# Carrying the first network's last norm into the second network's first instance, and splitting the second network's weights inside the last instance

## The chip, the cores and the metric

One core of one Trainium2 chip. The metric is the device time of one execution in microseconds (us); lower is better. Busy times, spans and timelines come from one profiled execution.

## What is computed

Two graph networks over 128 graphs of 64 nodes with 384 features, each with a residual and a norm around it, all in fp32:

```python
def _layernorm(x, axis=-1, eps=1e-05):
    m = jnp.mean(x, axis=axis, keepdims=True)
    v = jnp.var(x, axis=axis, keepdims=True)
    return (x - m) / jnp.sqrt(v + eps)
x = _layernorm(x + _L0_gnn_ref(x, adj, ...), axis=-1)
x = _layernorm(x + _L1_gnn_ref(x, adj, ...), axis=-1)
```

Each network has two layers. In network 0 a layer makes masked scores from two projections of the rows, an exponential weighting of a third projection, a norm with gain and bias, and a relu. In network 1 the scores are `softmax(h h^T)` times the adjacency; entries above the diagonal weight one projection, those below it another, the diagonal a third; norm and relu follow.

## The kernel before

**Tiling.** The 8192 rows are cut into 16 groups of 512 rows (4 tiles of 128 rows, two graphs to a tile). A step takes a pair of groups, so there are 8 steps; a step has four instances k = 0 to 3: layer 0 of group 0 and 1, then layer 1 of group 0 and 1. `network0` (line 120) runs its 8 steps and stores rows into the array `x1` in DRAM; `network1` (line 804) reads `x1` and writes `out`. Each product is formed of three matmuls of a high and a low half (`TERMS`), so each weight and each operand is split: ScalarE copies it into a reduced format (the high half), and VectorE or POOL (GpSimd) subtracts that from the original (the low half).

**Engines and order.** Each network is one block in which every engine has its own program, written out by hand: `body(it)` for a step, unrolled for the first and the last, a loop for those between. Engines meet only through semaphores. At the end of a block all engines wait for one another before the next block begins. TensorE fills a ring of six PSUM banks; VectorE drains them (`drained` counts this), and TensorE's `start` waits until a bank's last user is drained. The results of an instance (statistics, power, factors, scaling, on layer 1 also residual and final norm) are made during the next instance.

**End of network 0.** After `body(STEPS - 1, last=True)` the last group's statistics (line 674), the variance's power on POOL (`deviation`, 555), `factors` (695, 696), `scale` (703), `residual` (715, adding the input `X[1]`), `final_statistics` (728 to 734), POOL's `final_deviation` (559), `minus_mean` (739) and ScalarE's `normalise` (449) follow one another, and then SP stores the group (229). The weights of network 1 (`core.next_mats`, six of 128x1152) are loaded into four buffers `raw`; SP (line 214) waits on `next_w_lo` for a free one before it fetches the fifth and sixth. `NEXT_MATS` splits weights 0 and 1 at the end of instance 2, weight 2 at the end of instance 3, and weights 3 to 5 after all else: high halves on ScalarE (408), low halves on VectorE (610).

**Start of network 1.** SP's list is, in order: adjacency of group 1 (898), XB of group 1 (908: the same rows in 32x32 blocks, for turning them on VectorE, four transfers of 192 KB), ten constants (919, each spread over the partitions), X of group 1 (902), a wait for network 0's stores, then the loop over steps, whose first entry is XB of step 1. X and adjacency of group 0 are already there (291). TensorE turns X of group 0 (1039), makes score parts (971), waits for ScalarE's copy of the low product, completes the scores (980, 983), and only then starts the loop, which projects (999), turns E (991), projects on, and combines (1011). VectorE splits x (1445), takes the maxima (1290), waits for all constants (`c_in`) and for both groups' stores, and then enters `body(0, first=True)`: `add_bias` (1303), `turn_x` (1276), `mask_exp` (1312), maxima again, `sums` (1328 to 1336).

A steady instance 0 of either network already holds what ends the instance before it; in the first one of network 1 nothing came before, and those calls were left out:

```python
                    if k == 0 and not first:
                        normalise(it - 1, 1)
```

**End of network 1.** The same chain once more (1342, 1347, 1359, 1372, 1384 to 1395), with the norm of the last group on ScalarE (1110) and the last store (912).

Of the kernel before, what the change touches and what calls it, by code (L numbers as in the profile page):

```python
# [18 lines left out]
GT = 4  # L19
# [100 lines left out]
def network0(nc, core, x, x_t, adj, adj_t, w_left, w_right, w_lin_t, b_lin, ln_a, ln_b, out):  # L120
# [28 lines left out]
    with ctx:  # L149
# [54 lines left out]
        NEXT_MATS = (range(0, 2), range(2, 3), range(3, len(core.next_mats)))  # L204
# [4 lines left out]
        def _(sp):  # L209
# [83 lines left out]
            store(STEPS - 1, 1)  # L293
# [102 lines left out]
        def _(act):  # L396
# [55 lines left out]
            def body(it, first=False, last=False):  # L452
                for k in range(INST):
                    l, g = divmod(k, PAIR)
                    nl, ng = following(k)
                    split_n(it, l, g, range(0, KC))
                    if not nl and not (k and last):
                        for c in range(KC):
                            split_x(it + (k == INST - 1), ng, c)
                    if k < PAIR and not first:  # L460
                        normalise(it - 1, k)
                    split_n(it, l, g, range(KC, 2 * KC))
                    split_h(it, l, g, 0)
                    split_h(it, l, g, 1)
                    exps(it, l, g)
                    split_h(it, l, g, 2)
                    if nl:
                        split_t(it, nl, ng)
                    split_p(it, l, g)
                    split_h(it, l, g, 3)  # L470
                    if k == 0 and first:
                        for m in range(HEAD_MATS, len(mats)):
                            for c in range(KC):
                                split_weight(m, c)
                    if last and k >= PAIR:
                        for i in NEXT_MATS[k - PAIR]:
                            next_weight(i)
# [11 lines left out]
            for g in range(PAIR):  # L489
                normalise(STEPS - 1, g)  # L490
            for i in NEXT_MATS[PAIR]:
                next_weight(i)

        @block.gpsimd
        def _(pool):
# [9 lines left out]
            pool.memset(as_f32(HL[0][:, :, D:HLW]), 1.0).then_inc(hl_lo, SLOTS)  # L505

# [78 lines left out]

# [8 lines left out]
            final_deviation(STEPS - 1, 1)  # L594
# [6 lines left out]
        def _(dve):  # L601
# [5 lines left out]
            def next_weight(i):  # L607
                _, l, m = core.next_mats[i]
                dve.wait_ge(core.next_w_hi, i + 1)
                dve.tensor_tensor(W[l][m][1][:, :, :], raw[i % len(raw)][:, :, :],  # L610
                                  as_f32(W[l][m][0][:, :, :]), ALU.subtract).then_inc(core.next_w_lo, 1)
# [129 lines left out]
            def body(it, first=False, last=False):  # L741
                count[0] = V_STATISTICS + V_FINISH + V_RESIDUAL if first else 0
                for k in range(INST):
# [25 lines left out]
                    add_bias(it, l, g, 1)  # L769
                    mask_scores(it, l, g)  # L770
# [10 lines left out]
                    if last and k >= PAIR:  # L781
                        for i in NEXT_MATS[k - PAIR]:
                            next_weight(i)
# [13 lines left out]
            ended = scale(LAYERS - 1, 1, range(GT))  # L797
            residual(STEPS, STEPS - 1, 1, ended)
            final_statistics(STEPS, STEPS - 1, 1, ended)
            minus_mean(STEPS - 1, 1)  # L800
            for i in NEXT_MATS[PAIR]:
                next_weight(i)

def network1(nc, core, x, adj_t, b_upper, b_self, b_lower, ln_w, ln_b, out):
# [27 lines left out]
    with ctx:  # L832
# [62 lines left out]
        def _(sp):  # L895
# [14 lines left out]
            def store(step, g):  # L910
                sp.wait_ge(o_out, step * PAIR + g + 1)
                sp.dma_start(og[step * PAIR + g], O[g][:, :, :]).then_inc(stored[g], 16)
# [3 lines left out]
            for l in range(LAYERS):  # L916
                for dst, src in ((bias[:, l, UPPER], b_upper), (bias[:, l, LOWER], b_lower), (bias[:, l, SELF], b_self),
                                 (gain[:, l], ln_w), (beta[:, l], ln_b)):
                    sp.dma_start(dst, src[l].partition_broadcast(P)).then_inc(c_in, 16)
            load_x(0, 1)  # L920
            for g in range(PAIR):
                sp.wait_ge(core.stored[g], core.all_stored)
            with sp.Fori(0, STEPS - 1, 1) as it:
# [5 lines left out]
                sp.wait_ge(xt_made, (it * PAIR + 3) * KC)  # L929
                load_xb(it + 1, 1)  # L930
# [3 lines left out]
                sp.wait_ge(x_free[1], it + 1)  # L934
# [8 lines left out]
        def _(pe):  # L943
# [71 lines left out]
            def body(it, last=False):  # L1015
                for k in range(INST):
# [4 lines left out]
                    turn(it, l, g)  # L1021
                    project(it, l, g, 0, (LOWER, SELF))
# [18 lines left out]
            pe.wait_ge(identr_made, 1)  # L1041
            pe.wait_ge(cross_made, 1)
# [8 lines left out]
        def _(act):  # L1051
# [54 lines left out]
            def normalise(it, g):  # L1106

                act.wait_ge(nb_ready, it * PAIR + (g + 1))
# [4 lines left out]
            def body(it, first=False, last=False):  # L1113
                for k in range(INST):
# [20 lines left out]
                    if k == 0 and not first:  # L1135
# [11 lines left out]
            normalise(STEPS - 1, 1)  # L1147

        @block.gpsimd
        def _(pool):  # L1150
# [50 lines left out]
            def final_deviation(it, g):  # L1201
                pool.wait_ge(var2_ready, it * PAIR + (g + 1))
                pool.tensor_tensor(RS[g][:, :], VE[:, :], mhalf[:, :], ALU.pow).then_inc(rs_ready, 1)

            def body(it, first=False, last=False):
                for k in range(INST):
# [12 lines left out]
                    if k == 0 and not first:  # L1219
# [22 lines left out]
        def _(dve):  # L1242
            dve.memset(scratch[:, 0:1], 0.0).then_inc(drained, CREDIT + jobs.ahead)
            for g in range(PAIR):
                dve.memset(scratch[:, 2 + g:3 + g], 0.0).then_inc(stored[g], 16)
# [3 lines left out]
            dve.memset(scratch[:, 8:9], 0.0).then_inc(v_done, V_RESIDUAL + 1)  # L1249
# [3 lines left out]
            count = [0]  # L1253
# [112 lines left out]
            def residual(now, it, g, tiles, s):  # L1366

                if 0 in tiles:
                    dve.wait_ge(x_in[g], (it + 1) * 16)
                for t in tiles:  # L1370
                    own(now, s[t])
# [6 lines left out]
            def final_statistics(now, it, g, s):  # L1378
                for t in range(GT):
                    if t == GT - 1:  # L1380
                        dve.wait_ge(x_free[g], it + 1)
# [4 lines left out]
                dve.tensor_scalar(scratch[:, 10 + g:11 + g], FC[:, 0:1], 0.0, None, ALU.mult)  # L1386
# [5 lines left out]
            def minus_mean(it, g):  # L1392

                dve.wait_ge(rs_ready, it * PAIR + (g + 1))
                dve.scalar_tensor_tensor(NB[g][:, :], MV2[:, :, 0], -1.0, RS[g][:, :], ALU.mult, ALU.mult).then_inc(nb_ready, 1)

            def body(it, first=False, last=False):
                count[0] = V_RESIDUAL + 1 if first else 0
                for k in range(INST):
# [23 lines left out]
                    if ended:  # L1423
# [9 lines left out]
                    if ended:  # L1433
                        residual(it, before, pg, range(GT - 1, GT), ended)
# [13 lines left out]
            for g in range(PAIR):  # L1448
                dve.wait_ge(core.stored[g], core.all_stored)
# [10 lines left out]
            minus_mean(STEPS - 1, 1)  # L1460

# [37 lines left out]
```

## Time and profile before

| | before |
|---|---|
| median of 3 runs | 1734.5 us (1734.22 to 1734.54) |
| profiled execution, time | 1733.08 us |
| its span, first to last instruction | 1731.3 us |
| TensorE (PE) busy | 1674.5 us, 97% |
| VectorE (DVE) busy | 1310.5 us, 76% |
| ScalarE (ACT) busy | 726.3 us, 42% |
| GpSimd (POOL) busy | 923.3 us, 53% |
| mean granted TensorE clock | 0.988 of full |

How to read the rows further down: L999 is line 999 of the kernel. PE is a matmul, PEld a weight load, SPq a DMA issued by SP. `out<-in` gives the tensors (n_ for those of a network, core_ for shared ones), then partitions x elements and type. In a timeline a row has the start in us, the time it takes (of all its xN instructions), engine, line, operation; in brackets the idle time of the engine before it and what ended that. A mean busy PE is not PE at its peak, and idle time of an engine off the path costs nothing.

### The profile page before, as it was taken

How to read it: one execution, taken by the hardware profiler on the slowest of the kernel's cores; microseconds unless marked ns; L12 is line 12 of the kernel's file. 1: busy time of each engine (PE TensorE's matmuls, PEld its weight loads, DVE VectorE, ACT ScalarE, POOL GpSimd, SP SyncE). 2: the span in 40 equal slices, each digit the busy share in tenths (PEclk: the TensorE clock that was granted, in tenths of full speed). 3: DMA queues.
4: the chain of work that ended last, by engine and by line, in shares of the span. 5: the costliest groups of instructions: out<-in, count | busy, mean ns of one | idle time of the engine just before them, and what ended most of it. 6: DMA issues, size and time to landing. Idle time of an engine off the chain costs nothing.

```text
span 1731.3 us, 31264 instructions
## 1 busy us (share of the span) xinstructions
PE 1674.5 (97%) x9758; PEld 1593.5 (92%) x9758; DVE 1310.5 (76%) x3063; ACT 726.3 (42%) x1658; POOL 923.3 (53%) x961
## 2 busy tenths in 40 slices
PE   8999999999999999999499999999999999999994
PEld 7999999999999998999399999999999999999994
DVE  5676776767677587677667888888889888888866
ACT  5333343334334333343334444544544454454442
POOL 5354444535435353542355757657566575656743
PEclk9999999999999999999799999999999999999997
DMA  9012120211202021110231130311303013130201
GB/s 273 3 60 62 40 82 3 76 42 54 67 19 95 10 76 42 40 61 28 79 85 20 37 79 19 79 18 55 61 18 88 8 55 61 36 79 3 71 1 37
DMA packets 167282, 91.86 MB, mean 53 GB/s; under 512 B 121664, under 2 KB 161088, under 8 KB 167232
## 3 DMA queue, kind: packets, MB, share of 16 engines
q1 hardware_dynamic: 167232, 91.25, 18.9%
q8 instruction: 25, 0.41, 0.1%
q14 instruction: 25, 0.20, 0.0%
HBM read 66.06 MB, written 25.17 MB: 53 GB/s over the span
## 4 chain that ended last, share of the span: by engine, by line
PE 30%; DVE 7%; issue 6%; POOL 4%; ACT 2%; SPq 1%; DMA 0%; DVEq 0%; POOLq 0%; ACTq 0%
PE core_bank L999 21%; PE core_bank L1011 6%; POOL n_hl L1181 2%; DVE core_o L1347 2%; PE core_u L971 1%; PE core_bank L957 1%; DVE n_hb L1303 1%; POOL n_ht L1175 1%; DVE core_o L1329 1%; DVE core_o L1359 1%; ACT n_hs L1091 1%; DVE n_hs L1303 1%; PE core_u L991 1%; POOL n_p L1194 1%; PE core_u L980 1%
## 5 line engine op out<-in xcount | busy, mean ns | idle before, releaser
L999 PE MATMUL core_bank<-core_w,n_ht 128*128 128x384 f32 x3456 | 617.5, 336 | 1.2 <-DVE n_hb L1303 1.2
L999 PEld LDWEIGHTS core_bank<-core_w,n_ht 128*128 128x128 f32 x3456 | 598.3, 188 | 1.5 <-DVE n_hb L1303 1.5
L333 PE MATMUL core_bank<-n_ht,core_w 128*128 128x512 f32 x1728 | 404.6, 390 | 2.2 <-DVE core_w L605 2.2
L333 PEld LDWEIGHTS core_bank<-n_ht,core_w 128*128 128x128 f32 x1728 | 323.1, 188 | 67.9 <-POOL n_ht L513 2.5
L1181 POOL TENSOR_TENSOR n_hl<-n_hb,n_hl 128x384 fp32r<-128x384 f32 x256 | 271.8, 1082 | 76.7 <-ACT n_hl L1098 76.7
L551 POOL TENSOR_TENSOR n_hl<-n_hb,n_hl 128x384 fp32r<-128x384 f32 x128 | 119.6, 945 | 207.5 <-ACT n_hl L443 207.5
L356 PE MATMUL core_bank<-core_w,n_ht 128*128 128x384 f32 x1152 | 215.4, 337 | 0.0
L1098 ACT ACTIVATE n_hl<-n_hb 128x384 fp32r<-128x384 f32 x256 | 128.2, 521 | 205.8 <-DVE n_hb L1303 204.0
L646 DVE TENSOR_TENSOR n_n<-core_bank,n_n 128x512 fp32r<-128x512 f32 x192 | 131.6, 687 | 106.5 <-ACT n_n L427 105.2
L427 ACT ACTIVATE n_n<-core_bank 128x512 fp32r<-128x512 f32 x192 | 114.2, 596 | 229.2 <-PE core_bank L333 229.2
L356 PEld LDWEIGHTS core_bank<-core_w,n_ht 128*128 128x128 f32 x1152 | 200.1, 188 | 2.5
L1303 DVE TENSOR_TENSOR n_hb<-core_bank,n_bias 128x384 f32<-128x384 f32 x256 | 135.9, 548 | 49.0 <-PE core_bank L999 37.7
L1011 PE MATMUL core_bank<-n_hl,n_p 128*128 128x386 f32 x768 | 147.6, 341 | 0.7 <-POOL n_p L1194 0.7
L346 PE MATMUL core_u<-n_n,n_ht 128*128 128x256 f32 x1152 | 143.1, 283 | 0.3 <-DVE n_n L646 0.3
L346 PEld LDWEIGHTS core_u<-n_n,n_ht 128*128 128x128 f32 x1152 | 141.8, 191 | 0.6 <-DVE n_n L646 0.6
L443 ACT ACTIVATE n_hl<-n_hb 128x384 fp32r<-128x384 f32 x128 | 66.4, 526 | 165.7 <-DVE n_hb L663 165.7
L1011 PEld LDWEIGHTS core_bank<-n_hl,n_p 128*128 128x128 f32 x768 | 132.7, 189 | 0.9 <-issue 0.9
L1194 POOL TENSOR_TENSOR n_p<-n_em,n_p 128x1024 fp32r<-128x1024 f32 x32 | 77.2, 2411 | 67.0 <-ACT n_p L1104 67.0
L1091 ACT ACTIVATE n_hs<-core_o,n_nm 128x384 f32<-128x384 f32 x128 | 77.3, 605 | 84.5 <-DVE n_nm L1332 84.5
L555 POOL TENSOR_TENSOR n_sd<-n_mv,n_half 128x4 f32<-128x4 f32 x32 | 32.4, 1014 | 136.8 <-DVE n_mv L679 136.8
L656 DVE TENSOR_TENSOR n_um<-core_u,n_sm 128x512 f32<-128x512 f32 x64 | 44.3, 692 | 74.5 <-PE core_u L346 73.3
L1347 DVE SCALAR_TENSOR_TENSOR core_o<-core_o,n_nm,n_gain 128x384 f32<-128x384 f32 x128 | 98.4, 810 | 0.0
(122 smaller groups left out, 2305.8 us busy)
## 6 DMA issues: line engine op xcount, KB each, us to landing
n_f<-in_x_t SPq DMA_DIRECT2D x48, 256.0 KB, 4.4
core_x<-in_x SPq DMA_DIRECT2D x16, 768.0 KB, 4.5
x<-core_o SPq DMA_DIRECT2D x16, 768.0 KB, 3.8
core_x<-x SPq DMA_DIRECT2D x16, 768.0 KB, 4.5
out<-core_o SPq DMA_DIRECT2D x16, 768.0 KB, 3.6
n_xb<-x SPq DMA_DIRECT2D x60, 192.0 KB, 3.8
core_a<-in_adj SPq DMA_DIRECT2D x32, 64.0 KB, 3.0
n_at<-in_adj_t SPq DMA_DIRECT2D x32, 64.0 KB, 2.9
```

Source lines behind the costliest of these rows:

```text
L333: last = pe.matmul(ps[:, :], lhsT=W[l][side][a][:, k, c * P:(c + 1) * P], rhs=HT[g][b][:, k, :], start=(k == 0 and j == 0), stop=(k == KC ...
L346: last = pe.matmul(ubank[k][:, t * 2 * P:(t + 1) * 2 * P], lhsT=HT[g][a][:, c, cols], rhs=N[b][:, c, :, cols], start=(c == 0 and j == 0), ...
L356: last = pe.matmul(ps[:, 0:D], lhsT=HT[g][a][:, c, t * P:(t + 1) * P], rhs=W[l][2][b][:, c, :], start=(c == 0 and j == 0), stop=(c == KC - ...
L427: act.activation(N[0][:, i % KC, i // KC, :], bank[jobs.bank_of[name]][:, :], ACT.Copy).then_inc(n_hi, 1)
L551: pool.tensor_tensor(HL[1][:, t, 0:D], HB[:, t % SLOTS, :], as_f32(HL[0][:, t, 0:D]), ALU.subtract).then_inc(hl_lo, 1)
L646: dve.tensor_tensor(N[1][:, i % KC, i // KC, :], ps[:, :], as_f32(N[0][:, i % KC, i // KC, :]), ALU.subtract).then_inc(drained, 1 + absent)
L999: last = pe.matmul(ps[:, 0:D], lhsT=HT[g][:, a, c, t * P:(t + 1) * P], rhs=W[l][m][b][:, c, :], start=(c == 0 and j == 0), stop=(c == KC - ...
L1011: last = pe.matmul(ps[:, 0:HLW], lhsT=PR[a][:, side, t, :], rhs=HL[b][:, side, t, :], start=(side == UPPER and j == 0), stop=(side == LOWE ...
L1098: act.activation(HL[0][:, m, t, 0:D], HB[:, (2 * t + m) % SLOTS, :], ACT.Copy).then_inc(hl_hi, 1)
L1181: pool.tensor_tensor(HL[1][:, m, t, 0:D], HB[:, (2 * t + m) % SLOTS, :], as_f32(HL[0][:, m, t, 0:D]), ALU.subtract).then_inc(hl_lo, 1)
L1303: dve.tensor_tensor(dst, ps[:, 0:D], bias[:, l, m], ALU.add).then_inc(drained, 1)
L1347: ins = dve.scalar_tensor_tensor(O[g][:, t, :], O[g][:, t, :], NM[:, t:t + 1], gain[:, l, :], ALU.add, ALU.mult)
```

## The change

Three things are done.

1. **Weights.** `NEXT_MATS` goes. At the end of instances 2 and 3 ScalarE makes high halves 0, 1 and 4, 5, and POOL (no longer VectorE) the low halves, which alone count in `next_w_lo` now. In instance 3, between the second and third tile's bias, ScalarE makes high halves 2 and 3, ahead of the exponentials, and VectorE their low halves, ahead of `mask_scores`.
2. **The last norm of network 0.** Network 0 ends with VectorE's `scale` of the last group. Network 1 does the residual before its first maxima, and final statistics, power, mean and norm inside its first instance 0, where a steady one has them. Counters of network 1 (`nb_ready`, `rs_ready`, `var2_ready`, `o_out`, `x_free[1]`, `stored[1]`) therefore stand one higher. SP loads X of group 1 only after the residual, and stores the carried group once `o_out` is 1, ahead of its loop.
3. **Order and end of network 1.** TensorE unrolls its first step and there projects once before it completes the scores, twice more before it turns E. The very last norm goes from ScalarE to VectorE, as four `tensor_scalar`.

The diff, cut:

```diff
@@ network0, SP
             store(STEPS - 1, 0)
-            store(STEPS - 1, 1)
@@ network0, ScalarE body
                     split_h(it, l, g, 1)
+                    if last and k == INST - 1:
+                        next_weight(2)
+                        next_weight(3)
                     exps(it, l, g)
...
                     if last and k >= PAIR:
-                        for i in NEXT_MATS[k - PAIR]:
-                            next_weight(i)
+                        next_weight(4 * (k - PAIR))
+                        next_weight(4 * (k - PAIR) + 1)
...
-            for g in range(PAIR):
-                normalise(STEPS - 1, g)
-            for i in NEXT_MATS[PAIR]:
-                next_weight(i)
+            normalise(STEPS - 1, 0)
@@ network0, POOL
+            def next_weight(i):
+                _, l, m = core.next_mats[i]
+                pool.wait_ge(core.next_w_hi, i + 1)
+                pool.tensor_tensor(W[l][m][1][:, :, :], raw[i % len(raw)][:, :, :],
+                                   as_f32(W[l][m][0][:, :, :]), ALU.subtract).then_inc(core.next_w_lo, 1)
...
                     split_h(it, l, g, 3)
+                    if last and k >= PAIR:
+                        next_weight(4 * (k - PAIR))
+                        next_weight(4 * (k - PAIR) + 1)
...
             deviation(STEPS - 1, LAYERS - 1, PAIR - 1)
-            final_deviation(STEPS - 1, 1)
@@ network0, VectorE
                     add_bias(it, l, g, 1)
+                    if last and k == INST - 1:
+                        next_weight(2)
+                        next_weight(3)
                     mask_scores(it, l, g)
...
-            ended = scale(LAYERS - 1, 1, range(GT))
-            residual(STEPS, STEPS - 1, 1, ended)
-            final_statistics(STEPS, STEPS - 1, 1, ended)
-            minus_mean(STEPS - 1, 1)
-            for i in NEXT_MATS[PAIR]:
-                next_weight(i)
+            scale(LAYERS - 1, 1, range(GT))
+            dve.wait_ge(x_in[1], STEPS * 16)
@@ network1, SP
+            sp.wait_ge(x_free[1], 1)
             load_x(0, 1)
             for g in range(PAIR):
-                sp.wait_ge(core.stored[g], core.all_stored)
+                sp.wait_ge(core.stored[g], core.all_stored - g * 16)
+            sp.wait_ge(o_out, 1)
+            sp.dma_start(xg[GROUPS - 1], O[1][:, :, :]).then_inc(stored[1], 16)
             with sp.Fori(0, STEPS - 1, 1) as it:
@@ network1, TensorE
                     project(it, l, g, 0, (UPPER,))
-                    turn(it, l, g)
-                    project(it, l, g, 0, (LOWER, SELF))
+                    if first and k == 0:
+                        pe.wait_ge(identr_made, 1)
+                        pe.wait_ge(cross_made, 1)
+                        scores(0, 0, 0)
+                        project(it, l, g, 0, (LOWER, SELF))
+                        turn(it, l, g)
+                    else:
+                        turn(it, l, g)
+                        project(it, l, g, 0, (LOWER, SELF))
...
             score_parts(0, 0, 0)
-            scores(0, 0, 0)
-            pe.wait_ge(made, 1)
-            with pe.Fori(0, STEPS - 1, 1) as it:
+            body(0, first=True)
+            with pe.Fori(1, STEPS - 1, 1) as it:
@@ network1, ScalarE (POOL's final_deviation alike)
-                    if k == 0 and not first:
+                    if k == 0:
                         normalise(it - 1, 1)
...
-            normalise(STEPS - 1, 1)
@@ network1, VectorE
+            carried = {}
+            residual(0, -1, 1, range(GT), carried)
             maxima(0, 0, 0)
             dve.wait_ge(c_in, 16 * 5 * LAYERS)
-            for g in range(PAIR):
-                dve.wait_ge(core.stored[g], core.all_stored)
+            dve.wait_ge(core.stored[0], core.all_stored)
             body(0, first=True)
...
             minus_mean(STEPS - 1, 1)
+            dve.wait_ge(nb_ready, STEPS * PAIR + 1)
+            dve.wait_ge(o_out, STEPS * PAIR)
+            for t in range(GT):
+                ins = dve.tensor_scalar(O[1][:, t, :], O[1][:, t, :], RS[1][:, t:t + 1], NB[1][:, t:t + 1], ALU.mult, ALU.add)
+            ins.then_inc(o_out, 1)
```

In `body` of VectorE the first instance hands `carried` to `final_statistics` and `minus_mean`; these calls are those of a steady instance.

## Rows read from the trace of the kernel before

**Rows 1.** Busy time of each engine in three stretches, with granted clock and DMA share

```profile
840.00:850.00 10.00, 0.00 (x0) 0.00 (x0) 7.68 (x23) 1.01 (x2) 1.62 (x2) 0.50 0.14 50
...
862.00:863.00 1.00, 0.44 (x3) 0.23 (x2) 0.00 (x0) 0.51 (x2) 0.00 (x0) 0.96 1.09 171
...
1000.00:1108.00 108.00, 107.95 (x659) 107.03 (x658) 92.01 (x218) 50.28 (x130) 69.30 (x63) 1.00 0.19 46
```

**Rows 2.** Timeline of the end of network 0, all engines

```profile
834.27 0.76 PE L367 MATMUL core_bank<-n_hl,n_p 128*128 128x386 f32 x3 [0.26 <-POOL n_hl L551]
...
835.63 1.02 DVE L674 BATCH_NORM_STATS2 n_st<-core_bank 128x6 f32<-128x384 f32 x2
...
839.60 1.01 POOL L555 TENSOR_TENSOR n_sd<-n_mv,n_half 128x4 f32<-128x4 f32 x1 [5.47 <-DVE n_mv L679]
...
841.06 2.21 DVE L703 SCALAR_TENSOR_TENSOR core_o<-core_o,n_fc,n_beta 128x384 f32<-128x384 f32 x4
...
852.57 3.90 DVE L610 TENSOR_TENSOR core_w<-n_raw,core_w 128x1152 fp32r<-128x1152 f32 x3 [3.62 <-ACT core_w L408]
...
856.76 1.27 SPq L898 DMA_DIRECT2D core_a<-in_adj_t  x2
```

**Rows 3.** Timeline of the start of network 1, all engines

```profile
857.11 2.82 PE L1039 MATMUL core_bank<-core_ident,core_x 128*128 128x128 f32 x12 [22.08 <-DVE n_scratch L1250]
...
864.24 0.69 DVE L1290 TENSOR_REDUCE n_mx<-core_u 128x4 f32<-128x512 f32 x1 [2.94 <-PE core_u L983]
...
867.21 8.05 PE L999 MATMUL core_bank<-core_w,n_ht 128*128 128x384 f32 x45
...
875.84 1.02 DVE L1303 TENSOR_TENSOR n_hb<-core_bank,n_bias 128x384 f32<-128x384 f32 x2 [10.71 <-DMA n_beta<-in_L_gnn_ln_b]
...
876.45 9.64 PE L999 MATMUL core_bank<-core_w,n_ht 128*128 128x384 f32 x54 [1.20 <-DVE n_hb L1303]
...
887.99 3.60 POOL L1181 TENSOR_TENSOR n_hl<-n_hb,n_hl 128x384 fp32r<-128x384 f32 x4
...
890.25 0.69 DVE L1290 TENSOR_REDUCE n_mx<-core_u 128x4 f32<-128x512 f32 x1 [3.56 <-PE core_u L983]
...
897.35 0.92 ACT L1098 ACTIVATE n_hl<-n_hb 128x384 fp32r<-128x384 f32 x2
...
914.48 1.89 DVE L1276 STREAM_TRANSPOSE n_xt<-n_xb 128x512 f32<-128x512 f32 x3
```

**Rows 4.** Durations (ns, min/median/max) of one tile's or one line's instructions

```profile
L408 ACT ACTIVATE core_w<-n_raw x6: 1146/1150/1154, 806.7 to 853.5; 128x1152 fp32r<-128x1152 f32 x6
...
L610 DVE TENSOR_TENSOR core_w<-n_raw,core_w x6: 1352/1356/1359, 807.9 to 855.1; 128x1152 fp32r<-128x1152 f32 x6
...
L1194 POOL TENSOR_TENSOR n_p<-n_em,n_p x32: 2372/2404/2490, 885.6 to 1698.7; 128x1024 fp32r<-128x1024 f32 x32
...
L1181 POOL TENSOR_TENSOR n_hl<-n_hb,n_hl x256: 853/1021/1340, 877.0 to 1703.9; 128x384 fp32r<-128x384 f32 x128
```

**Rows 5.** Timeline of the last two instances of network 0

```profile
816.48 1.02 POOL L555 TENSOR_TENSOR n_sd<-n_mv,n_half 128x4 f32<-128x4 f32 x1 [8.77 <-DVE n_mv L679]
...
824.21 0.99 ACT L443 ACTIVATE n_hl<-n_hb 128x384 fp32r<-128x384 f32 x2 [4.14 <-DVE n_hb L663]
...
826.93 0.69 DVE L656 TENSOR_TENSOR n_um<-core_u,n_sm 128x512 f32<-128x512 f32 x1 [1.40 <-PE core_u L346]
...
833.27 0.86 POOL L551 TENSOR_TENSOR n_hl<-n_hb,n_hl 128x384 fp32r<-128x384 f32 x1
```

**Rows 6.** DMA issues of the page: count, KB each, median us to landing

```profile
n_xb<-x SPq DMA_DIRECT2D x60, 192.0 KB, 3.8
```

**Rows 7.** Timeline of the end of network 1

```profile
1718.93 1.96 DVE L1372 SCALAR_TENSOR_TENSOR core_o<-core_o,core_x 128x384 f32<-128x384 f32 x4
...
1723.25 0.17 DVE L1390 TENSOR_SCALAR n_ve<-n_mv 128x4 f32<-128x4 f32 x1
...
1724.74 2.50 ACT L1110 ACTIVATE core_o<-core_o,n_nb,n_rs 128x384 f32<-128x384 f32 x4 [7.88 <-DVE n_nb L1395]
```

More of the change, by code:

```diff
@@ L203, in network0 @@
         WARM = 18
-        NEXT_MATS = (range(0, 2), range(2, 3), range(3, len(core.next_mats)))
         block = ctx.enter_context(nc.Block())
@@ L780, in body @@
                                 split_weight(m, c)
-                    if last and k >= PAIR:
-                        for i in NEXT_MATS[k - PAIR]:
-                            next_weight(i)
                 assert count[0] == V_STEPS, (count[0], V_STEPS)
@@ L910, in store @@
             def store(step, g):
-                sp.wait_ge(o_out, step * PAIR + g + 1)
+                sp.wait_ge(o_out, step * PAIR + g + 2)
                 sp.dma_start(og[step * PAIR + g], O[g][:, :, :]).then_inc(stored[g], 16)
@@ L929, in _ @@
                 sp.wait_ge(xt_made, (it * PAIR + 3) * KC)
+                sp.wait_ge(stored[1], it * 16 + 16)
                 load_xb(it + 1, 1)
@@ L933, in _ @@
                 store(it, 0)
-                sp.wait_ge(x_free[1], it + 1)
+                sp.wait_ge(x_free[1], it + 2)
                 load_x(it + 1, 1)
@@ L1013, in combine, with body @@
                     last.then_inc(bank_full, 1)
-            def body(it, last=False):
+            def body(it, first=False, last=False):
                 for k in range(INST):
@@ L1218, in body @@
                         split_x(it + 1, k - PAIR)
-                    if k == 0 and not first:
+                    if k == 0:
                         final_deviation(it - 1, 1)
@@ L1252, in _ @@
             dve.memset(as_f32(HLO[NODES:P, :, 0:NODES]), CROSS).then_inc(cross_made, 1)
-            count = [0]
+            count = [GT + 1]
             def step(ins):
@@ L1366, in residual @@
             def residual(now, it, g, tiles, s):
-                if 0 in tiles:
+                carried = isinstance(it, int) and it < 0
+                if 0 in tiles and not carried:
                     dve.wait_ge(x_in[g], (it + 1) * 16)
                 for t in tiles:
-                    own(now, s[t])
+                    if not carried:
+                        own(now, s[t])
                     ins = dve.scalar_tensor_tensor(O[g][:, t, :], O[g][:, t, :], 0.0, X[g][:, t, :], ALU.max, ALU.add)
@@ L1380, in final_statistics @@
                     if t == GT - 1:
[L1381 removed]
+                        dve.wait_ge(x_free[g], it + 1 + g)
                     else:
@@ L1385, in final_statistics @@
                 own(now, s[GT - 1])
-                dve.tensor_scalar(scratch[:, 10 + g:11 + g], FC[:, 0:1], 0.0, None, ALU.mult)
+                dve.tensor_scalar(scratch[:, 10 + g:11 + g], gain[:, 0, 0:1], 0.0, None, ALU.mult)
                 for t in range(GT):
@@ L1392, in minus_mean @@
             def minus_mean(it, g):
-                dve.wait_ge(rs_ready, it * PAIR + (g + 1))
+                dve.wait_ge(rs_ready, it * PAIR + (g + 2))
                 dve.scalar_tensor_tensor(NB[g][:, :], MV2[:, :, 0], -1.0, RS[g][:, :], ALU.mult, ALU.mult).then_inc(nb_ready, 1)
             def body(it, first=False, last=False):
-                count[0] = V_RESIDUAL + 1 if first else 0
+                if not first:
+                    count[0] = 0
                 for k in range(INST):
@@ L1422, in body @@
                     mask_exp(it, l, g)
-                    if ended:
+                    if not some:
+                        ended.update(carried)
+                    elif ended:
                         residual(it, before, pg, range(GT - 1), ended)
@@ L1433, in body @@
                     if ended:
-                        residual(it, before, pg, range(GT - 1, GT), ended)
+                        if some:
+                            residual(it, before, pg, range(GT - 1, GT), ended)
                         final_statistics(it, before, 1 - g, ended)
```

14 lines of the change are left out of this document (5 added, 9 removed).

## The prediction

> **What bounds the kernel now.** I read the busy time by stretches first, then the timeline around the border between the two networks, then the prices of single operations. In a steady step TensorE is busy for 107.95 of 108 us [rows 1]. There no other engine's work is on the path, so the change, which leaves the steady steps as they are, can win or lose only at the border and at the very end. At the border TensorE idles: the last matmul of network 0 starts its group at 834.27 and ends at 835.03, the first of network 1 starts at 857.11, 22.08 us later [rows 2, 3]. What fills the gap is one chain on VectorE: statistics of the last instance from 835.63, a power on POOL at 839.60, the scaling to 843.27, then residual, final statistics, the norm and three weight splits, the last ending at 852.57 + 3.90 = 856.47 [rows 2]. 0.29 us later, at 856.76, all engines start network 1: the border is a barrier, and VectorE is the last to reach it [rows 2]. Behind the border there is a second bound: VectorE adds no bias before the last constant has landed, at 875.84, that is 19.1 us after the start; TensorE has filled its six banks (54 matmuls) at 867.21 + 8.05 = 875.26 and waits 1.20 us for the first bias [rows 3].
>
> **Last but one instance.** The low halves of next weights 0 and 1 go from VectorE to POOL. No row shows POOL on 1152 columns. The nearest is 1024 columns in 2.40 us [rows 4], which scales to 2.70; three times 384 columns at 1.34, the slowest seen, is 4.02, the upper bound [rows 4]. Below it, I bound by what VectorE takes, 1.36 [rows 4]. I take 2.70: same operation, nearest size. POOL's next work, the power at 816.48, came after 8.77 us of idleness [rows 5]; two splits from 807.8 on, where that begins, last until 813.2, so 3.3 us are left and this is hidden; if each took 4.0, it would end at 815.8, still in time. SP waits for these halves before it fetches weights 4 and 5, some 2.5 to 4 us later than before; they are needed at 835. VectorE's 2.6 us saved there bring nothing, as TensorE is full there.
>
> **Last instance.** Weights 2 and 3 are now split before the scores are masked. ScalarE ends its two row splits at 824.21 + 0.99 = 825.20 [rows 5]; high half 2 takes 1.15 [rows 4], to 826.35. VectorE waits for it, then takes 1.36 twice, to 829.1. Behind that wait stand both maskings; two of 0.69 end at 830.4, where they ended at 826.93 + 0.69 = 827.62 [rows 5]: 2.8 us late. Waiting for them is POOL's chain (adding and masking scores, the split of P, the power, the last row split), which ended at 833.27 + 0.86 = 834.13 [rows 5] and now ends at 836.9. The bias of the fourth tile, behind the same wait on VectorE, is late by less than that. TensorE's last group follows the row split and ends at 837.8 instead of 835.03. VectorE's statistics wait for the mean of group 0, so for POOL's power, and start near 836.3 (before: 835.63, [rows 2]); only 0.7 us of the delay counts, because VectorE formerly spent the time at this point waiting and splitting weight 2. The variance is ready 3.97 us after that start [rows 2]: 840.3.
> Now the queue: POOL has taken weights 4 and 5 in front of the power. They start at 836.9 and last 5.4 us, to 842.3. The power takes 1.01, to 843.3; the factors 0.45, the scaling 2.21 [rows 2], to 846.0; the barrier 0.29: **network 1 starts at 846.3 instead of 856.76, 10.4 us sooner.** Most of that is the 13.2 us between 843.27 and 856.47 that leave the chain; 2.8 us are given back, 0.7 for the masks and 2.1 for POOL's queue. Were POOL free in time, the power would start at 840.3 and the gain be 12.5; at 4.02 per split it would be 7.8. ScalarE's norm of group 0 now follows high halves 4 and 5 (1.15 each [rows 4]); it runs while VectorE makes the statistics, so it stays ahead of the barrier.
> The Trainium skill, SBUF — State Buffer, speaks against the move to POOL: VectorE and GpSimd share a port pair, an exclusive lock that an operation of VectorE with two SBUF inputs takes for its whole length. The rows agree so far that POOL's 384 column operation varies from 0.85 to 1.34 us [rows 4]; by this rule the sum would lie towards the 7.8.
>
> **Start of network 1.** Four residual operations on VectorE (1.96 together, [rows 7]) stand in front of the first maxima. VectorE was idle for 2.94 us just there, and for 10.71 us ahead of the first bias [rows 3], so the four fit in. TensorE now projects before the scores are complete and no longer idles while they are made ready. That saves nothing: its six banks are full earlier, and the 1.20 us stall grows. The path is SP's list of transfers, which starts at the barrier and ends with the constants. The x load of group 1 stays behind them; its new wait is met long before SP comes to it. So the 19.1 us go along with the start: 0 us. TensorE's clock is at its lower level, 0.50, while it idles and at 0.96 in the slice from 862 [rows 1], some 5 us after it starts again; the idle time of 9 instead of 22 us changes at most these 5 us, and they too are covered by the constants.
> In the first instance final statistics (at the end they take from 1720.89 to 1723.42, 2.5 us [rows 7]) fall into 3.56 us in which VectorE waits ahead of the maxima [rows 3]. The mean then waits for POOL, whose row splits end at 887.99 + 3.60 = 891.59, plus a power of 1.01: 892.6, some 1.1 us later than VectorE would go on. Behind it are the sums and with them the release of banks; a steady step carries the same wait in the same place and still has TensorE at 107.95 of 108 [rows 1]. 0 us.
>
> **End.** The last norm goes from ScalarE, 2.50 us, to four operations on VectorE. No row has one of this kind at 384 columns. From above: 1.96 for four two-tensor operations of this size; from below: 0.17 each for 4 columns, 0.7 [rows 7]. I take 1.96, the nearest in size: 0.5 us gained, and keep 1.8 as the other end.
> The Trainium skill, VectorE: DVE Perf Modes, the perf-mode tier table, says that an fp32 tensor_scalar within SBUF runs at twice the rate of an operation with two tensors; by its cycle table four would take some 1.0 us (an estimate), the gain be 1.5 and the time 1722.6. No row here shows that mode.
>
> **Sum.** 10.4 + 0.5 = 10.9 us. The profiled execution took 1733.1 (span 1731.3), so 1722.2 on its scale; the median of the runs is 1734.5, 1.4 above it, which gives **1723.6**.
>
> **Rivals.**
> VectorE paces the border, POOL is not in its way (its splits done early, or quick): gain 12.5 at the border, 0.5 to 1.8 at the end, 1720.2 to 1721.5. For it: only 2.1 us separate the cases. Against: POOL would have to take 1.7 us or less for each. 0.17.
> POOL is blocked or slow: 4.0 us per split, or the delay of the masks costs more than I have: gain 7.8 + 0.5, 1726.2. For it: the spread of 0.85 to 1.34. 0.15.
> Start of network 1 eats the gain: the constants land at nearly the old moment, since transfers and not SP's list are the limit, or another engine holds the barrier: within 3 us of before, 1732 to 1735. Against: nothing else is in flight, then as now. 0.05.
> Slower: SP now waits for the carried norm before it fetches the rows (XB) of step 1. On the old clock ScalarE comes to its next instance at 897.35 [rows 3]; with 1.1 of delay and 2.50 for the norm, this is done at 901. Store and XB, one after the other at XB's 3.8 us [rows 6], land by 908.7; VectorE turns them at 914.48 [rows 3]. 5.8 us in hand. If the norm slipped by an instance (27 us, a quarter of a step), XB would land 21.2 us late, less the 10.9: 10.3 us slower, 1744.8. It decides from a landing after 925.4 on the old clock. 0.04.
> The forecast has 0.59.
>
> **How the numbers follow.** The range takes in the forecast and the first two rivals and a little on either side for what I placed by hand (1 us): 1719.5 to 1727.5; what is left out has a chance near 0.12. A measurement of this kernel can tell 0.2%, 3.5 us. Faster by more: 0.92; within: 0.04; slower: 0.04.
>
> **What the changed profile would show.** TensorE's gap at the border about 9 us instead of 22.1, from 837.8 to 846.7; network 1 starting at 846.3; POOL's two splits of 1152 columns in front of its power; the first bias 19.1 us after the start, with a stall of TensorE of some 2.7 us before it; later groups all shifted alike. It would be wrong if VectorE is not last at the barrier, if the constants land at another distance from it, or if TensorE shows idleness in instances 1 and 2 of network 1.

## The result and the profile after

The changed kernel takes 1724.58 us in the median of 5 runs (1723.51 to 1725.59), the kernel before 1734.5 (5 runs): ratio 0.9941, 95% interval 0.9926 to 0.9955. 9.9 us were gained where 10.9 were forecast; 1724.58 lies in the range of the prediction.

The end of network 0 in the profile after, timeline, to be held against [rows 2] and [rows 5]:

```profile
827.95 2.84 DVE L616 TENSOR_TENSOR core_w<-n_raw,core_w 128x1152 fp32r<-128x1152 f32 x2 [1.65 <-ACT core_w L406]
...
836.05 3.89 PE L365 MATMUL core_bank<-n_hl,n_p 128*128 128x386 f32 x12 [4.38 <-DVE n_hb L669]
...
838.40 1.01 DVE L680 BATCH_NORM_STATS2 n_st<-core_bank 128x6 f32<-128x384 f32 x2
838.41 5.23 POOL L508 TENSOR_TENSOR core_w<-n_raw,core_w 128x1152 fp32r<-128x1152 f32 x2
...
843.58 1.02 POOL L559 TENSOR_TENSOR n_sd<-n_mv,n_half 128x4 f32<-128x4 f32 x1
...
845.04 2.21 DVE L709 SCALAR_TENSOR_TENSOR core_o<-core_o,n_fc,n_beta 128x384 f32<-128x384 f32 x4
...
847.54 1.27 SPq L900 DMA_DIRECT2D core_a<-in_adj_t  x2
```

POOL's power at 843.58 has no bracket: POOL was not idle, it came straight from its two splits. Network 1 starts at 847.54 instead of 856.76, 9.2 us sooner. But this execution was already late at its own beginning, in code that both kernels share. TensorE's first group of 18 projections, in the profile of before and of after:

```profile
20.97 3.31 PE L356 MATMUL core_bank<-core_w,n_ht 128*128 128x384 f32 x18
```

```profile
22.64 3.31 PE L354 MATMUL core_bank<-core_w,n_ht 128*128 128x384 f32 x18
```

From these rows on the same distance stays between them through network 0: counted from them, the scores of its last instance begin at 801.4 in every profile of this document, within 0.1 us. Counted so, the border, which is the start of network 1, came at 835.8 and comes at 824.9: **10.9 us sooner, where the prediction had 10.4.** All border times below are counted so; the text calls it "with the start-up taken out".

The start of network 1 after, against [rows 3]:

```profile
847.87 2.82 PE L1052 MATMUL core_bank<-core_ident,core_x 128*128 128x128 f32 x12 [7.92 <-DVE n_scratch L1258]
...
866.08 1.02 DVE L1311 TENSOR_TENSOR n_hb<-core_bank,n_bias 128x384 f32<-128x384 f32 x2 [9.54 <-DMA n_beta<-in_L_gnn_ln_b]
...
866.70 11.20 PE L1005 MATMUL core_bank<-core_w,n_ht 128*128 128x384 f32 x54 [2.77 <-DVE n_hb L1311]
...
882.81 0.16 DVE L1405 SCALAR_TENSOR_TENSOR n_nb<-n_mv,n_rs 128x4 f32<-128x4 f32 x1 [0.80 <-POOL n_rs L1212]
...
891.95 4.89 SPq L910 DMA_DIRECT2D n_xb<-x  x4
...
905.33 1.89 DVE L1284 STREAM_TRANSPOSE n_xt<-n_xb 128x512 f32<-128x512 f32 x3
```

The gap of TensorE is 7.9 us instead of 22.1. The first bias comes 18.54 us after the start (before 19.08), and TensorE waits 2.77 us for it instead of 1.20. The same 54 matmuls that took 9.64 us [rows 3] now take 11.20. The clock says why (busy time by stretches, after; the third number from the end is the granted clock):

```profile
866.00:868.00 2.00, 1.30 (x5) 1.31 (x6) 1.92 (x4) 0.99 (x2) 0.72 (x1) 0.74 0.19 71
868.00:870.00 2.00, 2.00 (x8) 2.00 (x7) 2.00 (x5) 0.15 (x1) 1.25 (x2) 0.50 0.00 0
...
872.00:878.00 6.00, 6.00 (x38) 6.00 (x37) 3.20 (x7) 3.24 (x6) 6.00 (x5) 1.00 0.00 0
```

It fell to its lower level, 0.50, just behind the stall and came back near 870.3. How far the kernels are apart once network 1 runs steadily is read at POOL's first power of step 1, in the profile before and after:

```profile
1005.05 1.31 POOL L1199 TENSOR_TENSOR n_fc<-n_vv,n_mhalf 128x4 f32<-128x4 f32 x1 [2.93 <-DVE n_vv L1342]
```

```profile
995.98 1.32 POOL L1208 TENSOR_TENSOR n_fc<-n_vv,n_mhalf 128x4 f32<-128x4 f32 x1 [2.93 <-DVE n_vv L1350]
```

That is 9.07 us as they stand, and 10.7 us with the start-up taken out. The end, timeline:

```profile
1716.11 1.65 DVE L1479 TENSOR_SCALAR core_o<-core_o,n_rs,n_nb 128x384 f32<-128x384 f32 x4
```

The four operations take 1.65 us where ScalarE took 2.50 [rows 7]: 0.85 us gained.

### The profile page after: what moved, and what is told of

Read it like the earlier page. It is cut to its first block and busy times, and to the rows that moved or that the text cites. A ratio compares the mean times of both kernels' runs of the same rounds, so it can differ in the third digit from the quotient of the medians.

```text
span 1721.8 us, 31190 instructions
## 1 busy us (share of the span) xinstructions
PE 1680.1 (98%) x9758; PEld 1599.3 (93%) x9758; DVE 1307.8 (76%) x3062; ACT 723.4 (42%) x1654; POOL 933.5 (54%) x965
## 5 line engine op out<-in xcount | busy, mean ns | idle before, releaser
L1208 POOL TENSOR_TENSOR n_fc<-n_vv,n_mhalf 128x4 f32<-128x4 f32 x32 | 42.1, 1315 | 103.0 <-DVE n_vv L1350 103.0
```

## Experiments

Runs of one kernel spread over 1 to 4 us, so five of them do not tell differences of about 1 us; there the profile is read, of which each kernel has one. The experiments were timed in four sets on different chips, the kernel before again beside each set (medians 1734.34, 1734.39, 1734.41 and 1733.75); the changed kernel was not, so that a difference of medians to it is that much less sure. In this table border and first bias come from each profile: border from TensorE's first group of 18, bias from the start of network 1. "Stall" is TensorE's wait for the first bias, and the next column the time of the 54 projections behind it. "Ahead" is how much sooner than in the kernel before step 1 has its first power, with the start-up taken out. "Splits only" is made from the kernel before, all others from the changed kernel.

| kernel | median us | border | first bias | stall | next 54 matmuls | ahead |
|---|---|---|---|---|---|---|
| before | 1734.5 | 835.8 | 19.08 | 1.20 | 9.64 | 0 |
| changed | 1724.58 | 824.9 | 18.54 | 2.77 | 11.20 | 10.7 |
| order of before | 1722.35 | 824.9 | 18.76 | 0.70 | 9.63 | 11.4 |
| norm on ScalarE | 1724.36 | 824.9 | 18.58 | 2.99 | 11.13 | 10.9 |
| carry only | 1723.16 | 826.4 | 18.66 | 3.47 | 11.22 | 9.2 |
| splits only | 1734.52 | 833.6 | 20.44 | 2.91 | 12.42 | -1.0 |
| constants first | 1719.13 | 824.9 | 10.01 | none | | 16.0 |
| constants first, order of before | 1720.68 | 824.9 | 9.97 | none | | 13.2 |
| splits spread | 1721.25 | 824.6 | 16.73 | 1.25 | 9.65 | 13.7 |
| constants first, spread | 1718.28 | 824.7 | 9.85 | none | | 15.3 |
| the same, warm | 1717.52 | 824.7 | 10.25 | none | | 17.2 |
| warm | 1722.04 | 825.0 | 17.38 | 1.64 | 9.65 | 12.6 |
| X ahead of constants | 1723.41 | 824.9 | 19.21 | 1.13 | 9.65 | 10.8 |
| constants behind XB | 1725.2 | 824.9 | 20.57 | 2.49 | 9.66 | 9.5 |

### TensorE's order of before

```diff
-                    if first and k == 0:
-                        pe.wait_ge(identr_made, 1)
-                        pe.wait_ge(cross_made, 1)
-                        scores(0, 0, 0)
-                        project(it, l, g, 0, (LOWER, SELF))
-                        turn(it, l, g)
-                    else:
-                        turn(it, l, g)
-                        project(it, l, g, 0, (LOWER, SELF))
+                    turn(it, l, g)
+                    project(it, l, g, 0, (LOWER, SELF))
...
+            pe.wait_ge(identr_made, 1)
+            pe.wait_ge(cross_made, 1)
             score_parts(0, 0, 0)
+            scores(0, 0, 0)
             body(0, first=True)
```

> The changed kernel with TensorE's order of before at the start of network 1 (scores completed before the first projection, E turned after it). My theory: the constants set when VectorE drains the first bank, 18.5 to 19.1 us after the barrier, whatever TensorE does before it; the time stays within 1 us of the changed kernel (1724.6), and TensorE's stall for the first bias shrinks from 2.77 to about 1.2 us. Rival: the longer stall is what let the granted clock fall to 0.5 afterwards (54 matmuls in 11.20 us instead of 9.64); then without it the clock stays at 1.0 there and the kernel gains 0.6 to 1.5 us. Rival two: the new order does save its two waits; then this is 1.8 us slower.

The time is 1722.35 us, 2.2 us under the changed kernel, which is more than the 1 us expected. The second rival falls: the new order saves nothing. The first one holds: the stall is 0.70 us, the clock stays up, and the 54 matmuls take 9.63 us. By the profiles, with the start-up taken out, this is worth 0.65 us at the first power of step 1. The rest of the 2.2 us is not explained. What is shown is that the new order is not a gain here; that it is a small loss by the longer stall and the clock behind it fits this pair of profiles.

### The last norm on ScalarE

```diff
-            dve.wait_ge(nb_ready, STEPS * PAIR + 1)
-            dve.wait_ge(o_out, STEPS * PAIR)
-            for t in range(GT):
-                ins = dve.tensor_scalar(O[1][:, t, :], O[1][:, t, :], RS[1][:, t:t + 1], NB[1][:, t:t + 1], ALU.mult, ALU.add)
-            ins.then_inc(o_out, 1)
...
# network1, ScalarE
             body(STEPS - 1, last=True)
+            normalise(STEPS - 1, 1)
```

> The changed kernel with only the very last norm back on ScalarE. Theory: the four operations take 2.50 us instead of 1.65, the end comes 0.85 us later, 1725.4, all else alike. Rival: the store or its landing hides the difference, 0.

The time is 1724.36 us where 1725.4 was expected: no difference in the medians. In the profile the norm takes 2.50 us again, and from the mean at 1715.47 to the end of the span at 1722.2 it is 6.7 us, against 5.9 in the changed kernel. So the 0.85 us stands in the profile, the store does not hide it, and it is below what five runs tell.

### One half of the change at a time

Carry only, and splits only:

```diff
# network0, VectorE
             scale(LAYERS - 1, 1, range(GT))
+            for i in NEXT_MATS[PAIR]:
+                next_weight(i)
```

> The changed kernel with the weight splits where they were before (VectorE, weights 3 to 5 behind the last scaling). Theory: the masks are not late, the scaling ends at 843.3 on the clock of before, three low halves follow without waiting for ScalarE, 3.9 us, barrier at 847.5: 9.2 us sooner than before, against 10.9 for the whole change, so some 1.7 us slower than the changed kernel, 1726.3. Rival: without the carry and the splits both being off the tail nothing much is gained, since each alone leaves the other on it; then this gains under 5 us on the kernel of before.

The second cut is shown against the changed kernel as well; network 1 is that of before in it.

```diff
# network0, VectorE
-            scale(LAYERS - 1, 1, range(GT))
+            ended = scale(LAYERS - 1, 1, range(GT))
+            residual(STEPS, STEPS - 1, 1, ended)
+            final_statistics(STEPS, STEPS - 1, 1, ended)
+            minus_mean(STEPS - 1, 1)
```

> The kernel of before with only the weight splits moved as in the change; residual, final statistics and norm of the last group stay at the end of network 0, network 1 is that of before. Theory: the scaling ends at 846.0 (2.8 us later than before), 5.7 us to the mean, 2.5 us for ScalarE's norm, barrier at 854.5: 2.3 us sooner, 1732.2. Rival: the delay of the masks eats it all and it is 0 or slower.

The carry alone brings the border 9.4 us forward (9.2 expected) and gives 1723.16 where 1726.3 was expected: no slower than the whole change. The splits alone bring it 2.2 us forward (2.3 expected) and give 1734.52 where 1732.2 was expected: nothing. Their profile shows where the 2.2 us went, in SP's issues and TensorE:

```profile
854.83 0.39 SPq L228 DMA_DIRECT2D x<-core_o  x1
...
855.62 1.78 SPq L905 DMA_DIRECT2D core_a<-in_adj_t  x2
...
876.68 12.42 PE L1006 MATMUL core_bank<-core_w,n_ht 128*128 128x384 f32 x54 [2.91 <-DVE n_hb L1310]
```

The last group's store is issued just ahead of the border there and lands 3.7 us later, while network 1's list begins. The constants land 20.44 us after the start instead of 19.08, and the longer stall is followed by the low clock: 54 matmuls in 12.42 us. That the store is what delays the constants was not tested. The order of TensorE is that of before here, so the low clock is not bound to the new order. In the whole change no such store is in flight.

So all that the medians show of the gain is the carry. The profiles say more, with the start-up taken out, at the first power of step 1: the carry alone is 9.2 us ahead of the kernel before, the splits alone are 1.0 us behind it, and both together are 10.7 us ahead. On top of the carry the splits are worth 1.6 us there and 1.5 at the border, but the medians do not show it.

### The constants first

```diff
-            load_a(0, 1)
-            load_xb(0, 1)
             for l in range(LAYERS):
...
+            load_xb(0, 1)
+            load_a(0, 1)
```

> The changed kernel with one edit: at the start of network 1 SP issues the ten constants first, then XB and the adjacency of group 1. Theory: SP's list behind the barrier is what holds VectorE's first bias at 18.5 us after it, makes TensorE stall for 2.8 us and lets the clock fall; with the constants first the bias comes at 10 to 13 us, the stall goes, 54 matmuls take 9.6 us, and combine starts some 28 us after the barrier instead of 31.6: 3 to 4 us faster than the changed kernel, 1721. Rival: the transfers share one bandwidth, so XB now lands late and VectorE waits for it instead; then 0 to 1 us.

```profile
859.44 1.02 DVE L1311 TENSOR_TENSOR n_hb<-core_bank,n_bias 128x384 f32<-128x384 f32 x2 [1.58 <-DMA n_beta<-in_L_gnn_ln_b]
...
863.84 1.90 DVE L1284 STREAM_TRANSPOSE n_xt<-n_xb 128x512 f32<-128x512 f32 x3 [2.92 <-DMA n_xb<-x]
```

The time is 1719.13 us, 5.5 us under the changed kernel, more than the 3 to 4 expected; in the profiles it is 5.3 us at the first power of step 1. The bias comes 10.0 us after the start. XB is indeed late and VectorE waits 2.92 us for it, as the rival said, but TensorE is busy for the whole of the ten us from 860 to 870. The constants were the bound.

> As the one with the constants first, but with TensorE's order of before. Theory: once the constants no longer bound the start, TensorE's two waits (0.86 and 0.95 us) are on the path, so this is 1.8 us slower than the constants first with the new order, 1722.8; that would show that the reorder is worth its 1.8 us only behind another edit. Rival: the order never matters, difference 0.

The time is 1720.68 us: by the medians the order of before costs 1.6 us here, 1.8 expected, and the ranges of the two overlap. By the profiles it is 2.8 us at the first power of step 1. Its two waits of 0.86 and 0.95 us, 1.8 together, stand in the profile; the rest goes with the clock, which came back 3.6 us after the start of network 1 in the one and 5.5 in the other. That is not shown to come from the order: with the new order and the splits spread (below) it was 6.3. The reorder pays once the constants do not bound the start; with them as the bound it did not.

### The splits spread

```diff
# POOL, ahead of split_h(it, l, g, 0)
+                    if last and k == INST - 1:
+                        next_weight(2)
# VectorE, between the two maskings; ScalarE makes 2 to 4 before split_h(it, l, g, 0)
+                    if between and k == 0:
+                        next_weight(3)
# VectorE, behind the last add_bias
+                    if last and k == INST - 1:
+                        next_weight(4)
```

> The changed kernel with the splits of the last instance spread over idle times: ScalarE makes high halves 2 to 4 before the row splits, POOL low half 2 before its first row split and 5 ahead of the last power, VectorE low half 3 between the two maskings and 4 while it waits for POOL's power. Theory: the masks come as early as in the kernel before, the power no longer waits for POOL's splits, the barrier comes 2.3 us sooner and the time is 1722.3. Rival: the distance from barrier to constants grows or TensorE's stall takes it, 0 to 1 us.

```profile
821.78 2.68 POOL L510 TENSOR_TENSOR core_w<-n_raw,core_w 128x1152 fp32r<-128x1152 f32 x1 [3.70 <-ACT core_w L406]
822.33 3.95 DVE L729 SCALAR_TENSOR_TENSOR core_o<-core_o,core_x 128x384 f32<-128x384 f32 x4
...
842.26 1.01 POOL L561 TENSOR_TENSOR n_sd<-n_mv,n_half 128x4 f32<-128x4 f32 x1 [1.32 <-DVE n_mv L693]
```

The four residuals one by one (ns, min/median/max):

```profile
L729 DVE SCALAR_TENSOR_TENSOR core_o<-core_o,core_x x4: 544/546/2544, 822.3 to 825.7; 128x384 f32<-128x384 f32 x4
```

A miss in its mechanism. The power now waits for VectorE and no longer stands behind splits, but the border comes only 0.3 us sooner, not 2.3. While POOL splits weight 2, VectorE's four residuals, which have two inputs in SBUF, take 3.95 us instead of 1.96. They are not all slower: one takes 2.54 us, the others 0.54 to 0.55 as without the split, so that it is one wait; by the starts it is the first of them, which ends at 824.87, 0.4 us behind POOL's split (824.46). That split took 2.68 us, as elsewhere. POOL had been idle there, yet not for free. The 3.3 us between the medians come from elsewhere: in the profile the constants landed 16.73 us after the start, and the clock stayed up.

> Constants first and splits spread together. Theory: the two gains lie in different stretches and add, 3.5 + 2.3: 1718.7. Rival: they share a bound, and this is no faster than the better one of the two.

The time is 1718.28 us against 1719.13 for the constants first alone: within the spread; the border comes 0.2 us sooner. At the first power of step 1 the profile is 0.7 us behind that of the constants first alone, where the clock came back sooner. The two gains do not add, since the spreading has next to none.

### Keeping TensorE busy at the border

```diff
+            pe.wait_ge(u_masked, STEPS * INST * 2 + 2)
+            for _ in range(WARM):
+                pe.transpose(ubank[0][:, 0:P], ident[:, :], ident[:, :])
             combine(STEPS - 1, LAYERS - 1, PAIR - 1)
+            for _ in range(2 * WARM):
+                pe.transpose(ubank[0][:, 0:P], ident[:, :], ident[:, :])
```

It was run twice: on top of the constants first and the splits spread, and on the changed kernel alone ("warm").

> Constants first and splits spread, and TensorE turns a constant tile 18 times before its last combine and 36 times after it, into a bank that nobody reads. Theory: the clock stays at 1.0 through the border, the first transposes of network 1 take 1.5 us instead of 2.8 and the score parts 1.6 instead of 2.9; with no wait for constants behind them, up to 2 us of this reach the end: 1716.5. Rival: ScalarE's and VectorE's turn of x is the path there, 0 to 0.5 us.

```profile
848.37 1.53 PE L1064 MATMUL core_bank<-core_ident,core_x 128*128 128x128 f32 x12 [1.46 <-DVE n_scratch L1270]
```

The time is 1717.52 us, the lowest median of all. The first transposes take 1.53 us instead of 2.82. The 0.8 us between the medians are not resolved, but the profile is 1.9 us ahead of that without the turns at the first power of step 1, which is the size expected ("up to 2 us").

> The changed kernel with the same 18 and 36 turns of a constant tile and nothing else. Theory: whatever TensorE gains before the constants land it loses in its stall for the first bias, which grows from 2.8 to 4 us or more; 0 us, or up to 0.5 slower. Rival: the slow clock at the start of network 1 is on the path, then 1.5 to 2.5 us faster.

The time is 1722.04 us, 2.5 us under the changed kernel where 0 was expected; the ranges do not overlap, and the profile is 1.8 us ahead at the first power of step 1. The turns ended some 4.6 us before network 1's first transposes, and those ran at the low clock as before (2.82 us). What differs is behind: bias at 17.38, stall 1.64, clock up. The stall shrank where it was expected to grow. The expectation failed since it took the landing of the constants as fixed; whether the turns have a part in the earlier landing is not shown.

### Making the stall longer

```diff
             load_xb(0, 1)
+            sp.wait_ge(xb_in, XB_DMAS * 16)
+            sp.wait_ge(x_free[1], 1)
+            load_x(0, 1)
             for l in range(LAYERS):
```

Both with TensorE's order of before; the first without the wait on `xb_in`.

> The changed kernel with TensorE's order of before (stall 0.70 us there, clock kept at 1.0) and X of group 1 loaded ahead of the constants instead of behind them. Theory: the stall for the first bias, not the order, makes the clock fall: the constants land 1.5 to 3 us later, the stall is 2.5 us or more, the clock falls to 0.5 behind it and 54 matmuls take 11 us instead of 9.63; 2.5 to 4.5 us slower than with the old order alone, 1725.5. Rival: the clock fell for another reason; then the stall grows, but the 54 matmuls stay at 9.6 us.

> The changed kernel with TensorE's order of before, and SP waiting for XB to land before it issues X of group 1 and then the constants. Theory: the constants land 2.5 to 4 us later than the 18.8 us of the old order alone, TensorE stalls 3 to 5 us for the first bias, the clock falls behind that stall although the order is the old one, 54 matmuls take 11 us or more instead of 9.63; 1722.4 + 3 + 1 = 1726.5. Rival: the order of TensorE's work made the clock fall; then they stay at 9.6 us, 1725.5.

Both miss; they are held against the order of before, 1722.35 us. The first takes 1723.41 (1725.5 expected) and changes the landing by 0.45 us. X moves beside the constants either way: in the changed kernel it is issued at 859.74, behind the last of them, and lands 8.3 us later, after theirs at 866.1. The second takes 1725.2 (1726.5 expected). It delays the landing by 1.8 us, TensorE stalls 2.49 us, and the clock still stays up, with 9.66 us for the 54 matmuls. By the profiles it is 1.9 us behind at the first power of step 1: it costs what it delays. So that the length of the stall alone makes the clock fall is not shown. Over the ten profiles with a stall the two go together: up to 2.49 us the 54 matmuls took 9.63 to 9.66, from 2.77 on 11.1 to 12.4, under either order. What else decides it is open.

## Why the prediction was right, point by point

- **What bounds, and the barrier.** Right. VectorE was last at the border, the gap went, and later instances moved along.
- **Last but one instance, hidden.** Right: POOL's two splits took 5.32 us (forecast 5.4), and 3.26 us of idleness were left before the power (forecast 3.3). 1152 columns on POOL take 2.66 us; 2.70 was scaled from 1024 columns.
- **Last instance.** Right within half a us. The masks end 2.7 us late (2.8). POOL's splits push the power back, as worked out. TensorE's last combine was not foreseen well: it waited 4.38 us for a bias of VectorE, its clock fell to 0.50 at 836.2, right behind that wait, and its 12 matmuls took 3.89 us in one go. The group ends at 838.3 on the clock of before, where 837.8 was forecast. VectorE's statistics start 0.4 us later than forecast, and POOL covers that. In the sum the border is 10.9 us sooner against 10.4.
- **The port rule against the move to POOL** (the Trainium skill, SBUF — State Buffer, Who interferes with whom). In the change the moved splits took 2.63 to 2.68 us each, and the sum did not go towards 7.8: VectorE's large operations beside them have an input in PSUM. In the experiment that put one beside the residual, with two inputs in SBUF, one operation of VectorE took 2.54 us instead of 0.55. There the trace agrees with the rule, by which the second to begin waits: POOL's split had begun first (821.78 against 822.33), and VectorE waited. The prediction had priced the rule as a slower POOL only.
- **Start of network 1, 0 us.** The step that is off. Its mechanism was right: constants as the bound, a longer stall (2.77, forecast 2.7), no gain from the reorder. But "0 us" left out what TensorE's clock does behind the stall: 11.20 instead of 9.64 us for 54 matmuls. Part is absorbed, since TensorE formerly waited 0.73 us for POOL further on. As the two profiles stand, the kernel is 9.75 us ahead of before at the end of the stall and 9.07 at the first power of step 1: the term that was put at 0 cost 0.7 us. Against it stands that the constants landed 0.5 us nearer to the start than before.
- **Carried statistics, mean and norm, 0 us.** Right: the mean waits 0.80 us for POOL (1.1), and TensorE is not held up in the instances behind. The slower case, XB late behind the carried norm, did not come: its four transfers were issued from 891.95 on, and VectorE turned them at 905.33 without a wait.
- **End.** 0.85 us against 0.5. The mis-sized term is the four `tensor_scalar`: 0.41 us each from start to start, below the 0.49 taken from the two-tensor row. The Trainium skill, VectorE: DVE Perf Modes, perf-mode tier table and cycle table, would have one at some 0.26 us by twice the rate (an estimate). The trace shows 0.47 us for one, and 0.41 from start to start, so that doubled rate is not seen here.
- **The total.** In this pair of profiles: 10.9 at the border, 0.5 from the constants' landing, less 1.7 at the beginning of the execution, 0.7 behind the stall and 0.4 over the steady steps, plus 0.85 at the end: 9.5, as the spans have it (1731.3 and 1721.8). With the start-up taken out it is 11.2 us against the 10.9 forecast. That this is so near is in part luck: the border, the landing and the end gave 1.4 us more than forecast, and clock and steady steps took 1.1 back. The 0.4 over the steady steps is unexplained. The two halves of the change were forecast together; taken apart, the medians show only the carry.

## What to carry to other kernels

At a border between two stages, what stands last on the slowest engine's chain counts in full; moving it into the next stage's first instance, where steady ones already carry it, brought the border 9.4 us forward, and 9.2 of them were still there a step later. Then look at what the next stage's first instance itself waits for: putting ten constants ahead of a bulky load that is needed later was worth over half as much again. An engine's idle time is not free room where its operations can hold up those of a busy engine, as POOL's split did with the residual. And filling TensorE's banks earlier helps nothing while a transfer sets when they are drained.

## Not expected of the hardware

- Executions differ at their own beginning: TensorE's first group of 18 projections started between 20.97 and 24.54 us in the profiles, after the same code, with the granted clock shown as 1.00 throughout in those of before and after. Three matmuls of 512 columns took 0.93 us in the one and 1.62 in the other. The cause is open. The kernel before has one profile, and it is the earliest of the fourteen; whether the change has a part in that is not shown.
- The landing of the ten constants, with the same list of transfers in front, lay between 16.7 and 18.8 us after the start of network 1 in six profiles with the changed network 1. That is as much as some of the effects studied; its cause is open too.
- Stalls of 2.8 to 3.5 us in an otherwise full TensorE came with 3 to 7 us at the lower clock, in four profiles; in three of them it fell behind the stall, in the splits only in the stall itself. Those of 0.7 to 2.5 us, in six profiles, did not.
